# Two attentions on eight cores: heads masked on the queries in place of the keys, and the second attention's ring laid beside the first's operands, with its first four products and two shifts moved into the first's last run

## The chip, the cores and the metric

The kernel runs on the 8 cores of one Trainium2 chip, each core with a quarter of the rows of one of the two batches; the cores exchange nothing. The metric is the time of the slowest core in device microseconds, the median of several runs.

## What is computed

The input `x` is 2 x 1024 x 128. Four layers follow, each on the normalised input and each added to `x`: a causal differential attention, a routed feed-forward layer, an attention across 16 heads within every token, and the same feed-forward layer again. What matters here, shortened:

```python
# first attention: 32 half heads of width 4, T = 1024, causal
att = softmax(where(causal, (q * hd**-0.5) @ k.T / sqrt(hd), -inf))
att = att[:, :, 0] - lambda_full * att[:, :, 1]
x = x + (rms_norm(att @ v) * gamma * 0.8) @ w_proj
x = x + ffn(layernorm(x))
# second attention: per token, H = 16 heads; C x C scores of channels, C = 64, causal
scores = Q[..., :, None] * K[..., None, :]          # b s h q k
w = softmax(where(k <= q, scores, -inf))
x = x + einsum(w, V) @ Wo + bo
x = x + ffn(layernorm(x))
```

## The kernel before

**Layout.** A core owns 256 tokens, two tiles of 128. It computes keys and values of all 1024 tokens of its batch itself (`phase_a1`), then the first attention (`phase_first`), then the second (`phase_second`). Each of these is a block of its own: no engine begins with the next one before all have left the last. Engines meet at semaphores alone; the order on each engine is the order in the code.

**The first attention.** The 32 half heads are taken four at a time: 8 groups x 2 tiles = 16 *runs*. A run of the first tile has 4 blocks of 128 keys, one of the second tile 8: 96 blocks in all. Code of the second tile counts its blocks as *steps* 0 to 63 (`now(s)`), so run 13 is steps 40 to 47, run 14 is 48 to 55 and run 15 is 56 to 63. Queries and keys are split in three bfloat16 parts, spread over 96 rows of the operands `rq` and `rk` (six pairs of parts, 16 rows each); rows 96 to 107 carry the negated row maxima (`M_ROW`), the rows after them the masks of later blocks (`B_ROW`). To tell four half heads apart in one operand, the keys are multiplied with a column of zeros and ones for each head (`pad`, from `rk_all` into `rk`, 96 x 512 at a time, 4 for a run's tile): 19 on VectorE, 23 on ScalarE, 22 on GpSimd.

For a run g there is this chain. TensorE makes scores of a block for the maxima (`maximum_scores`, an *item* of 128 queries x 4 heads x 128 keys in one of three PSUM banks), VectorE reduces them (`maximum`), and after the last block joins the maxima (`a_negm`). GpSimd splits these in three parts (`split`, five small operations), TensorE turns them into rows (`maximum_rows`), and VectorE copies them to the queries' operand (`add_rows`). Then TensorE makes the scores again, keys on the rows (`scores`), ScalarE takes exp (`a_ex`), TensorE multiplies with the values (`values`) and ScalarE copies the output once a run (`copy_o`, in the second block of the next run). `items_at(g, at)` lists which items stand at a block; those of run g + 2 stand in run g:

```python
            if g + 1 < RUNS and at == (4 if blocks_of(g) == NB else 2):
                here.append(("rows", g + 1, 0))
            if g + 2 < RUNS:
                each = blocks_of(g + 2) // blocks_of(g)
                here += [("max", g + 2, u) for u in range(at * each, (at + 1) * each)]
```

Between the blocks of the second tile lies the rest of the first tile's work (`side`): heads joined, feed-forward, normalisation, then the second attention's keys (steps 44 and 47), keys by head (50, 55), scans over them (51, 56), the queries (60) and the products of the scans' extremes with the queries (61).

**The second attention.** For each tile it goes through 24 chunks, each 4 keys x up to 32 queries x 16 heads (2048 elements a partition, the odd ones from 256 up). A chunk is multiplied by VectorE (`multiply`, L1230, four chunks ahead) into `p_ring` (8 slots), shifted by its maximum on GpSimd (`shift`, L1321), exp on ScalarE (L1373), multiplied with the values by VectorE (L1279) into `ev_ring`, and both rings are added up by TensorE with transposing products (L1420). The second tile's heads and feed-forward layer lie between the first chunks: VectorE waits there for products of TensorE and small steps of ScalarE.

## Time and profile before

| | |
|---|---|
| median of 3 runs | 315.65 us (315.39 to 315.88) |
| the profiled execution | 316.46 us |
| its span on the slowest core (core 6) | 314.4 us; the others 312.0 to 313.5 us |
| TensorE busy | 258.6 us, 82% |
| VectorE busy | 270.2 us, 86% |
| ScalarE busy | 160.5 us, 51% |
| GpSimd busy | 215.1 us, 68% |

The span is from the first to the last instruction of a core; the execution's own time is 2.1 us longer. Busy time is a mean over stages: the first attention runs from about 24 to 125 us, the second from there to the end.

### The profile page before, as it was taken

To read this page: it belongs to the slowest core of one execution; us is meant where nothing else is said; L and a number is where in the kernel's file an instruction comes from. 1 tells how busy PE (TensorE), PEld (TensorE's weight loads), DVE (VectorE), ACT (ScalarE), POOL (GpSimd) and SP (SyncE) were. 2 spreads that over 40 slices of the span, in tenths; PEclk is the share of its full clock that TensorE was granted. 3 is DMA by queue.
4 is the path that set the end of the run, shared out by engine and by line. 5 is a ranking of instruction groups with operands and counts; after the bars stand their busy time and mean duration, and the time that the engine had idled before them with its cause. 6 is when DMAs were issued, how large, how long until landed. Compare 5 with 4: busy or idle time off the path is not lost.

```text
span 314.4 us, 6766 instructions; the slowest of 8 cores (312.0 to 314.4 us)
## 1 busy us (share of the span) xinstructions
PE 258.6 (82%) x2720; PEld 199.0 (63%) x2720; DVE 270.2 (86%) x395; ACT 160.5 (51%) x288; POOL 215.1 (68%) x166
## 2 busy tenths in 40 slices
PE   0817788888999998477898999998788987989972
PEld 0611455454666556166887688787687975978971
DVE  2757999999899846978999999999999999999922
ACT  2333776456776655163667553554553454356422
POOL 3001266679985110899999999676999999999600
...
GB/s 183 191 121 97 138 27 254 87 2 3 5 3 2 2 2 0 2 0 0 4 0 2 0 2 0 2 0 1 2 0 3 0 2 0 2 0 0 10 0 8
DMA packets 6222, 9.12 MB, mean 29 GB/s; under 512 B 3056, under 2 KB 5008, under 8 KB 5808
## 3 DMA queue, kind: packets, MB, share of 16 engines
...
q8 instruction: 21, 0.34, 0.5%
...
## 4 chain that ended last, share of the span: by engine, by line
DVE 28%; PE 18%; issue 11%; ACT 2%; DVEq 0%; POOL 0%; POOLq 0%
PE ps L1420 14%; DVE b_ev_ring L1279 14%; DVE b_p_ring L1230 11%; PE ps L619 2%; ACT b_p_ring L1373 1%; PE ps L1437 1%; PE ps L620 1%; PE ps L579 0%; DVE s_bn L479 0%; DVE s_g L558 0%; DVE b_low L665 0%; DVE b_m L664 0%; PE ps L514 0%; DVE s_oh L432 0%; PE ps L505 0%
## 5 line engine op out<-in xcount | busy, mean ns | idle before, releaser
L1321 POOL TENSOR_TENSOR b_p_ring<-b_p_ring,b_m 128x2048 f32<-128x2048 f32 (+7 forms) x48 | 156.3, 3290 | 7.4 <-DVE b_p_ring L1230 7.2
L1373 ACT ACTIVATE b_p_ring<-b_p_ring 128x2048 f32<-128x2048 f32 (+7 forms) x48 | 66.3, 1409 | 44.7 <-POOL b_p_ring L1321 44.7
L1420 PE MATMUL ps<-k_first,b_ev_ring 128*128 128x128 f32 (+3 forms) x576 | 73.4, 279 | 10.3 <-DVE b_ev_ring L1279 10.1
L1230 DVE TENSOR_TENSOR b_p_ring<-ps,b_key 128x2048 f32<-128x2048 f32 (+7 forms) x48 | 79.3, 1658 | 0.7 <-PEq L676 0.7
L1279 DVE TENSOR_TENSOR b_ev_ring<-b_p_ring,ps 128x2048 f32<-128x2048 f32 (+7 forms) x48 | 78.9, 1653 | 0.7 <-ACT b_p_ring L1373 0.7
L1420 PE MATMUL ps<-k_first,b_p_ring 128*128 128x128 f32 (+3 forms) x576 | 73.6, 279 | 4.9 <-ACT b_p_ring L1373 4.9
L1420 PEld LDWEIGHTS ps<-k_first,b_ev_ring 128*128 128x128 f32 (+3 forms) x576 | 63.9, 138 | 15.2 <-DVE b_ev_ring L1279 13.5
L1420 PEld LDWEIGHTS ps<-k_first,b_p_ring 128*128 128x128 f32 (+3 forms) x576 | 64.2, 138 | 8.6 <-ACT b_p_ring L1373 5.7
L1034 DVE TENSOR_REDUCE a_blocks_max<-ps 128x4 f32<-128x512 f32 x96 | 62.1, 683 | 4.9 <-PE ps L838 2.1
L1021 ACT ACTIVATE a_ex<-ps 128x512 f32<-128x512 f32 (+1 forms) x96 | 44.5, 488 | 31.9 <-PE ps L884 23.4
L838 PE MATMUL ps<-rk,rq 128*128 128x512 bf16 x80 | 31.0, 400 | 10.3 <-DVE rk L1046 8.6
L782 POOL TENSOR_SCALAR rk<-rk_all,k_small 96x512 bf16<-96x512 bf16 x22 | 34.3, 1566 | 1.1
L772 POOL CAST a_mrows<-a_negm 128x4 bf16<-128x4 f32 x48 | 9.4, 196 | 36.2 <-DVE a_negm L1039 34.2
L880 PE MATMUL ps<-rq,rk 128*128 128x128 bf16 (+3 forms) x384 | 32.4, 208 | 0.2
L880 PEld LDWEIGHTS ps<-rq,rk 128*128 128x128 bf16 x384 | 23.0, 98 | 12.3 <-ACT a_ex L1021 2.2
L894 PE MATMUL ps<-a_ex,v 128*32 128x128 f32 (+3 forms) x768 | 25.2, 250 | 2.0 <-ACT o_all L971 1.9
L894 PEld LDWEIGHTS ps<-a_ex,v 128*32 128x32 f32 x768 | 17.8, 109 | 10.8 <-issue 4.8
L619 PE MATMUL ps<-k_wqkv,b_xt 128*128 128x512 f32 x32 | 17.2, 619 | 0.6 <-DVE b_p_ring L1230 0.2
L977 ACT ACTIVATE rk<-rk_all,k_small 96x512 bf16<-96x512 bf16 x23 | 16.1, 712 | 2.9 <-DMA rk_all<-rows_k 2.9
L838 PEld LDWEIGHTS ps<-rk,rq 128*128 128x128 bf16 x80 | 7.9, 100 | 13.4 <-issue 9.5
L669 POOL TENSOR_TENSOR b_m<-b_low,b_m 128x512 f32<-128x512 f32 x4 | 5.1, 1282 | 13.4 <-POOLq L676 11.5
L884 PE MATMUL ps<-k_halves 128*128 128x128 bf16 x64 | 14.0, 220 | 0.0
...
## 6 DMA issues: line engine op xcount, KB each, us to landing
...
```

The lines of the kernel that those rows point to most:

```text
L619: nc.tensor.matmul(bank, self.xt[:, it], k["wqkv"][:, i, cols], start=True, stop=False)
L782: nc.gpsimd.tensor_scalar(into, of, scale, None, ALU.mult).then_inc(pool_padded.sem, 1)
L838: nc.tensor.matmul(dst, rq[:, n, t * P:(t + 1) * P], rk[:, n, :, u * P:(u + 1) * P], start=True, stop=True).then_inc(item_psum.sem, 1)
L880: last = nc.tensor.matmul(dst[:, hh * w:(hh + 1) * w], rk[:, n, hh, kb * P:(kb + 1) * P], rq[:, n, t * P + lo:(t + 1) * P], start=hh == 0, ...
L894: last = nc.tensor.matmul(ps[32 * hh:32 * hh + 32, O_BANK, lo:P], v1[:, kb, 2 * n + hh // 2:2 * n + hh // 2 + 2, :].rearrange("p n c -> p ...
L1021: nc.scalar.activation(ex[:, e % EX_SLOTS, :, 0:w], src, ACT.Exp).then_inc(exp_done.sem, 1)
L1034: nc.vector.tensor_reduce(blocks_max[:, g % 2, u], item_bank(i).rearrange("p (h c) -> p h c", h=4), X, ALU.max).then_inc(item_taken.sem, 1)
L1230: nc.vector.tensor_tensor(chunk(p_ring, c), over_rows(ps[:, Q_BANK], c), over_queries(key[:, buf, j0:j0 + ROWS, :], c), ALU.mult).then_inc ...
L1279: nc.vector.tensor_tensor(chunk(ev_ring, c), chunk(p_ring, c), over_queries(values(c), c), ALU.mult).then_inc(ev_done.sem, 1)
L1321: nc.gpsimd.tensor_tensor(pc, pc, over_rows(m[:, half].rearrange("p i h -> p (i h)"), c), ALU.subtract).then_inc(shifted.sem, 1)
L1373: nc.scalar.activation(pc, pc, ACT.Exp).then_inc(exp_done.sem, 1)
L1420: last = nc.tensor.matmul(ps[0:width, bank, b // IB * P:(b // IB + 1) * P], rows[:, r, b:hi].rearrange("p i h -> p (i h)"), k["ident"][:], ...
```

## The change

**Masks.** The keys' operand keeps one copy without heads (`rk`, 8 groups x 1024), and the queries get one for each head (`rq_heads`, 8 x 4 x 256). A mask is now over 128 queries. VectorE and ScalarE make those of run 0, two heads each; GpSimd makes all others, four heads in one operation of 96 x 512 (`mask`), mask g + 3 behind the split of run g. The scores are one product for all four heads (keys stationary, 4 x w queries moving), the block maxima four (queries of a head stationary, 128 keys moving), a diagonal item 16 in place of 4, and turned maxima 4 narrow ones in place of one. The copy of these rows goes from VectorE to ScalarE, ahead of the exp of a run's last block. The constant rows are loaded in four transfers in place of nine, and run 0's and the others' stand apart.

**Items.** Turned rows of run g + 1 stand ahead of the scores of run g's last block, and each block of the second tile carries one maximum: in its first half those of run g + 1, in its second those of run g + 2. Runs 6 and 7 have six maxima each in place of eight, and run 14 has four in place of none.

**Ring.** `p_ring` moves to the object that both attentions share. The first attention's exps lie in its slots 4 and 5, and three tiles of the phase before it in slots 4 to 6. The keys of the second attention move to steps 43 and 45, keys by head to 47 and 51, scans to 48 and 52, queries to 55, products of extremes to 56. The first four products stand at steps 58 to 61, and GpSimd does the first addition of extremes and two shifts behind its last split.

```diff
+def constant_rows(sp, a, rk, rq_heads, chunk, loaded):
+
+    g0, g1 = CHUNKS[chunk]
+    sp.dma_start(rk[M_ROW:, g0:g1], a["rk_rows"].unsqueeze(1).broadcast_to([P - M_ROW, g1 - g0, T])).then_inc(loaded, 16)
+    sp.dma_start(rq_heads[M_ROW:, g0:g1].rearrange("p n h q -> p n (h q)"),
+                 a["rq_rows"].unsqueeze(1).broadcast_to([P - M_ROW, g1 - g0, 4 * OWN])).then_inc(loaded, 16)
...
-            if g + 1 < RUNS and at == (4 if blocks_of(g) == NB else 2):
+            if g + 1 < RUNS and at == blocks_of(g) - 1:
                 here.append(("rows", g + 1, 0))
-            if g + 2 < RUNS:
-                each = blocks_of(g + 2) // blocks_of(g)
-                here += [("max", g + 2, u) for u in range(at * each, (at + 1) * each)]
+            if g < 6:
+                here.append(("max", g + 2, at))
+            elif g == 6:
+                here += [("max", 8, u) for u in ((0, 1), (2,), (3, 4), (5,))[at]]
+            elif g == 7:
+                here += [("max",) + one for one in (((8, 6), (8, 7)), ((9, 0),), ((9, 1), (9, 2)), ((9, 3),))[at]]
+            elif at < 4 and g + 1 < RUNS:
+                here.append(("max", g + 1, at + 4))
+            elif at >= 4 and g + 2 < RUNS:
+                here.append(("max", g + 2, at - 4))
...
-            def pad(p, hh):
-
-                pool.wait_ge(keys_spread[spread_of(p)], SPREAD)
-                into, of, scale = padded(p, hh)
-                nc.gpsimd.tensor_scalar(into, of, scale, None, ALU.mult).then_inc(pool_padded.sem, 1)
+            def mask(g):
+
+                t, n = tile_of(g), group_of(g)
+                pool.wait_ge(queries_spread[spread_of(g)], SPREAD)
+                nc.gpsimd.tensor_tensor(rq_heads[0:M_ROW, n, :, t * P:(t + 1) * P],
+                                        rq[0:M_ROW, n, t * P:(t + 1) * P].unsqueeze(1).broadcast_to([M_ROW, 4, P]),
+                                        k["head_b"][0:M_ROW, :].unsqueeze(2).broadcast_to([M_ROW, 4, P]), ALU.mult).then_inc(pool_masked.sem, 1)
...
+            mask(1)
 
             for g in range(RUNS):
                 split(g)
...
-                for p, hh in POOL_PADS[PADS_DONE[g - 1] if g else 0:PADS_DONE[g]]:
-                    pad(p, hh)
+                for later in ((2, 3) if g == 0 else (g + 3,)):
+                    if later < RUNS:
+                        mask(later)
+            for c in range(SHIFTED_BEFORE):
+                second.pool_shift(pool, 0, c)
+            pool.wait_ge(second.shifted.sem, second.shifted.at(0, SHIFTED_BEFORE))
...
-                    nc.tensor.matmul(dst, rq[:, n, t * P:(t + 1) * P], rk[:, n, :, u * P:(u + 1) * P], start=True, stop=True).then_inc(item_psum.sem, 1)
+                    for hh in range(4):
+                        last = nc.tensor.matmul(dst[:, hh * P:(hh + 1) * P], rq_heads[:, n, hh, t * P:(t + 1) * P], rk[:, n, u * P:(u + 1) * P],
+                                                start=hh == 0, stop=hh == 3, skip_group_check=True)
+                    last.then_inc(item_psum.sem, 1)
...
-                for hh in range(4):
-                    last = nc.tensor.matmul(dst[:, hh * w:(hh + 1) * w], rk[:, n, hh, kb * P:(kb + 1) * P], rq[:, n, t * P + lo:(t + 1) * P],
-                                            start=hh == 0, stop=not crossed and hh == 3, skip_group_check=True)
+                last = nc.tensor.matmul(dst.rearrange("p (h w) -> p h w", w=w), rk[:, n, kb * P:(kb + 1) * P], rq_heads[:, n, :, t * P + lo:(t + 1) * P],
+                                        start=True, stop=not crossed, skip_group_check=True)
...
+                    if at == blocks_of(g) - 1 and g + 1 < RUNS:
+                        add_rows(g + 1)
                     act.wait_ge(st_psum.sem, e + 1)
...
-                if now(51):
+                if now(48):
                     second.vector_scans(dve, 0, 0, bank)
+                if now(52):
+                    second.vector_scans(dve, 0, 1, bank)
                 if now(56):
-                    second.vector_scans(dve, 0, 1, bank)
-                if now(61):
                     second.vector_maxima(dve, 0, 0, bank)
+                for c in range(AHEAD):
+                    if now(58 + c):
+                        second.vector_product(dve, 0, c, bank)
...
-            multiply(0, 0, 0, True)
             for part in range(2):
                 small.vector_heads(dve, 1, part, (side_bank, side_bank2)[part])
             small.vector_pairs(dve, 1)
-            multiply(0, 0, 1, True)
             small.vector_mean_squares(dve, 1)
-            multiply(0, 0, 2, True)
             small.vector_scale(dve, 1, side_bank)
-            multiply(0, 0, 3, True)
             all_tiles(tile)
```

VectorE at the end of the first attention, before: the last maxima of run 15 (`a_blocks_max`, joined in `a_negm`), two scans of keys by head, rows of run 15, two more scans, extremes times queries (`b_m`, `b_low`), and behind the change of parts the first product into the ring.

```order
L1034 TENSOR_REDUCE a_blocks_max<-ps 128x4 x4
L1039 TENSOR_REDUCE a_negm<-a_blocks_max 128x4
L642 SCALAR_TENSOR_TENSOR b_kmax<-k_halves,ps 128x512
L643 SCALAR_TENSOR_TENSOR b_kmin<-k_halves,ps 128x512
L1056 CAST rq<-ps 32x128
L642 SCALAR_TENSOR_TENSOR b_kmax<-k_halves,ps 128x512
L643 SCALAR_TENSOR_TENSOR b_kmin<-k_halves,ps 128x512
L664 SCALAR_TENSOR_TENSOR b_m<-ps,b_kmax 128x512
L665 SCALAR_TENSOR_TENSOR b_low<-ps,b_kmin 128x512
L676 UNCONDITIONAL_BRANCH
L1221 UNCONDITIONAL_BRANCH
L1230 TENSOR_TENSOR b_p_ring<-ps,b_key 128x2048
```

The same place of the changed kernel; the branches are the change of parts there too.

```order
L661 SCALAR_TENSOR_TENSOR b_kmax<-k_halves,ps 128x512
L662 SCALAR_TENSOR_TENSOR b_kmin<-k_halves,ps 128x512
L1119 TENSOR_REDUCE a_blocks_max<-ps 128x4 x3
L1124 TENSOR_REDUCE a_negm<-a_blocks_max 128x4
L661 SCALAR_TENSOR_TENSOR b_kmax<-k_halves,ps 128x512
L662 SCALAR_TENSOR_TENSOR b_kmin<-k_halves,ps 128x512
L683 SCALAR_TENSOR_TENSOR b_m<-ps,b_kmax 128x512
L684 SCALAR_TENSOR_TENSOR b_low<-ps,b_kmin 128x512
L709 TENSOR_TENSOR b_p_ring<-ps,b_key 128x2048
L709 TENSOR_TENSOR b_p_ring<-ps,b_key 128x256
L709 TENSOR_TENSOR b_p_ring<-ps,b_key 128x2048
L709 TENSOR_TENSOR b_p_ring<-ps,b_key 128x512
```

The first scans now stand ahead of three maxima of run 15 and their join, and four products stand ahead of the change of parts.

GpSimd from the first attention's last split on, before: the end of that split (`a_mrows`), the change of parts, then the addition of the extremes and the shifts.

```order
L775 TENSOR_TENSOR a_negm<-a_negm,a_mrows 128x4
L772 CAST a_mrows<-a_negm 128x4
L676 UNCONDITIONAL_BRANCH
L1313 UNCONDITIONAL_BRANCH
L669 TENSOR_TENSOR b_m<-b_low,b_m 128x512
L1321 TENSOR_TENSOR b_p_ring<-b_p_ring,b_m 128x2048
L1321 TENSOR_TENSOR b_p_ring<-b_p_ring,b_m 128x256
L1321 TENSOR_TENSOR b_p_ring<-b_p_ring,b_m 128x2048
```

And of the changed kernel:

```order
L840 CAST a_mrows<-a_negm 128x4
L688 TENSOR_TENSOR b_m<-b_low,b_m 128x512
L718 TENSOR_TENSOR b_p_ring<-b_p_ring,b_m 128x2048
L718 TENSOR_TENSOR b_p_ring<-b_p_ring,b_m 128x256
L725 UNCONDITIONAL_BRANCH
L1340 UNCONDITIONAL_BRANCH
L718 TENSOR_TENSOR b_p_ring<-b_p_ring,b_m 128x2048
```

The addition and two shifts have gone ahead of the change of parts.

TensorE in a run of the second tile, before: values (L894), scores of four heads (L880), an item (L838), and the run's diagonal item (L841 and four strips, L844).

```order
L880 MATMUL ps<-rq,rk 128x32 x4
L884 MATMUL ps<-k_halves 128x128
L841 MATMUL ps<-k_halves 128x512
L844 MATMUL ps<-rk,rq 32x512 x4
L894 MATMUL ps<-a_ex,v 32x128 x4
L894 MATMUL ps<-a_ex,v 32x96 x4
L880 MATMUL ps<-rq,rk 128x128 x4
L566 MATMUL ps<-k_first,s_down 32x128
L838 MATMUL ps<-rk,rq 128x512
L880 MATMUL ps<-rq,rk 128x128 x4
```

And of the changed kernel, from a run's first steps to its diagonal item (L912 and L916) and the scores behind it; the exps carry the ring's name there.

```order
L957 MATMUL ps<-rq_heads,rk 128x512
L907 MATMUL ps<-rk,rq_heads 128x128 x4
L957 MATMUL ps<-rq_heads,rk 128x512
L578 MATMUL ps<-k_small,s_xnT 128x128
L583 MATMUL ps<-k_wu,s_downT 128x128
L912 MATMUL ps<-k_halves 128x512
L916 MATMUL ps<-rk,rq_heads 32x128 x16
L971 MATMUL ps<-b_p_ring,v 32x128 x8
L957 MATMUL ps<-rq_heads,rk 128x512
```

One product of 512 columns stands for four of 128 in the scores, four of 128 for one of 512 in an item, and 16 strips for four in the diagonal one, which has moved from a run's last block to its middle.

## Rows read from the trace of the kernel before

**Rows 1.** Busy time by stretch: length, each engine's busy us (instructions), granted clock, DMA.

```profile
31.00:79.00 48.00, 39.57 (x665) 24.48 (x665) 45.36 (x104) 29.72 (x72) 30.79 (x68) 0.99 0.36 86
79.00:103.00 24.00, 23.38 (x413) 15.06 (x411) 21.75 (x52) 17.36 (x50) 17.42 (x25) 1.00 0.01 3
103.00:125.00 22.00, 21.10 (x342) 12.19 (x340) 13.43 (x20) 13.34 (x31) 1.91 (x10) 1.00 0.01 1
130.00:141.00 11.00, 6.52 (x28) 5.40 (x29) 9.25 (x10) 5.91 (x12) 11.00 (x5) 0.53 0.01 1
145.30:180.00 34.70, 29.54 (x228) 26.25 (x227) 34.53 (x29) 21.05 (x24) 34.55 (x9) 0.95 0.01 1
180.00:213.00 33.00, 33.00 (x249) 26.88 (x248) 32.29 (x25) 15.68 (x13) 27.60 (x11) 1.00 0.00 1
```

The engines stand in the order TensorE products, TensorE weight loads, VectorE, ScalarE, GpSimd.

**Rows 2.** Groups of VectorE from 31 to 79 us: busy us, mean ns, idle before.

```profile
L1034 DVE TENSOR_REDUCE a_blocks_max<-ps 128x4 f32<-128x512 f32 x54 | 34.8, 683 | 0.6
L1046 DVE TENSOR_SCALAR rk<-rk_all,k_small 96x512 bf16<-96x512 bf16 x12 | 4.5, 377 | 0.0
L1052 DVE CAST rq<-ps 32x128 bf16<-32x128 f32 x7 | 2.1, 297 | 0.2
```

**Rows 3.** TensorE in order of time, end of run 11, start of run 12: start, us, what.

```profile
94.72 0.40 PE L844 MATMUL ps<-rk,rq 96*32 96x512 bf16 x4
94.95 0.56 PE L894 MATMUL ps<-a_ex,v 128*32 128x128 f32 x16
95.44 0.40 PE L880 MATMUL ps<-rq,rk 128*128 128x128 bf16 x4
...
95.78 0.38 PE L838 MATMUL ps<-rk,rq 128*128 128x512 bf16 x1
96.00 0.39 PE L880 MATMUL ps<-rq,rk 128*128 128x128 bf16 x4
96.22 0.38 PE L838 MATMUL ps<-rk,rq 128*128 128x512 bf16 x1
96.53 0.38 PE L894 MATMUL ps<-a_ex,v 128*32 128x64 f32 x16
96.84 0.34 PE L880 MATMUL ps<-rq,rk 128*128 128x128 bf16 x3
```

**Rows 4.** Groups of GpSimd, shapes apart, over the span.

```profile
L1321 POOL TENSOR_TENSOR b_p_ring<-b_p_ring,b_m 128x2048 f32<-128x2048 f32 x20 | 91.2, 4565 | 3.0 <-DVE b_p_ring L1230 2.8
L782 POOL TENSOR_SCALAR rk<-rk_all,k_small 96x512 bf16<-96x512 bf16 x22 | 34.3, 1566 | 1.1
...
L772 POOL CAST a_mrows<-a_negm 128x4 bf16<-128x4 f32 x48 | 9.4, 196 | 36.2 <-DVE a_negm L1039 34.2
```

**Rows 5.** ScalarE's copies of the output of run 0 and run 5.

```profile
37.29 0.25 ACT L971 COPY o_all<-ps 128x128 f32<-128x128 f32 x1
...
58.27 0.27 ACT L971 COPY o_all<-ps 128x128 f32<-128x128 f32 x1 [0.41 <-PE ps L894]
```

**Rows 6.** Groups of ScalarE from 10 to 20 us: a copy from PSUM into bfloat16.

```profile
L263 ACT CAST rows_k<-a_ps_k 128x512 bf16<-128x512 f32 x2 | 1.2, 586 | 2.4 <-PE a_ps_k L317 2.4
```

**Rows 7.** The first scores in order of time.

```profile
30.90 0.61 PE L880 MATMUL ps<-rq,rk 128*128 128x128 bf16 x4
```

**Rows 8.** VectorE's scans as a group, over the span.

```profile
L642 DVE TENSOR_TENSOR_SCAN b_kmax<-k_halves,ps 128x512 f32<-128x512 bf16 x4 | 4.9, 1214 | 3.0 <-PE ps L620 3.0
```

**Rows 9.** The change from the first to the second attention, in order of time.

```profile
120.95 1.08 PE L619 MATMUL ps<-k_wqkv,b_xt 128*128 128x512 f32 x2
121.96 0.39 PE L620 MATMUL ps<-bias,ones 3*128 3x512 bf16 x1
125.08 2.29 DVE L1230 TENSOR_TENSOR b_p_ring<-ps,b_key 128x2048 f32<-128x2048 f32 x1 [0.66 <-PEq L676]
135.05 3.67 PE L1420 MATMUL ps<-k_first,b_p_ring 128*128 128x128 f32 x16 [1.01 <-ACT b_p_ring L1373]
142.78 0.20 DVE L519 TENSOR_TENSOR s_pr<-ps,k_small 128x36 f32<-128x36 f32 x1 [2.77 <-PE ps L514]
```

309 lines of the change are left out of this document (150 added, 159 removed).

## The prediction

> **What bounds the kernel now.** I read the busy time by stretch first [rows 1]. From 31 to 79 us VectorE works 45.4 of 48 us while TensorE works 39.6: VectorE sets the pace of the first attention's first tile and of the second tile's first run and a half. From 79 to 103 TensorE works 23.4 of 24 and takes over. From 103 to 125 TensorE works 21.1 of 22, VectorE only 13.4 and GpSimd 1.9. The second attention is different: from 145.3 to 180 VectorE (34.5 of 34.7) and GpSimd (34.6 of 34.7) are both full, and from 180 to 213 TensorE is (33.0 of 33). A gain in the first attention is therefore worth what VectorE, then TensorE lose of it, and after about 145 us nothing in the change touches the work: the second attention simply starts earlier or later.
>
> What VectorE does from 31 to 79 [rows 2]: 54 maxima 34.8 us, 12 masks of keys 4.5, rows of maxima copied 2.1 (seven, and two more of the same size behind them). What TensorE pays [rows 3]: four products of 128 columns go from 96.00 to 96.22, one of 512 from 95.78 to 96.00, so both are 0.22; the four narrow strips of a diagonal block 0.23 (94.72 to 94.95); 16 products by values 0.31 (96.53 to 96.84), 19 ns apart.
>
> **Scores and maxima.** The scores go from four products to one and the block maxima from one to four. By [rows 3] both are 0.22 either way: nothing, in 96 and 80 blocks. The 16 diagonal items go from 4 narrow products of 512 columns to 16 of 128. Four strips run side by side, so I take 0.23 as before. The nearest row for 16 products in strips is 0.31, that is 0.08 more each; the group before it (94.95, next scores 0.49 later) would be 0.26 more. The bounds are 0 and 16 x 0.26 = 4.2 us; I take the lower, since the array's columns are the same number. The Trainium skill ("TensorE: Matmul & The Clock Gate", section "Wait — 56ns, not 53.3ns?") says that starts of matmuls never come closer than about 25 ns; by that rule 16 take 0.40 and the 16 items cost 2.7 us more. The trace does not agree for products in different strips, with 19 ns [rows 3], and I keep to the row. The rows of maxima turn in four products, not one: 3 x 0.056 = 0.17 a run, no cover in TensorE's stretches.
>
> **VectorE and ScalarE.** VectorE loses the key masks (4.5) and nine copies of rows (2.7) before 79 us, and four maxima fall later (2.5), because each block now has one maximum. Its 45.4 becomes 35.7. TensorE's 39.6 gains 9 x 0.17 and loses 4 x 0.22: 40.2, now the larger. The 48 us can therefore not fall below 40.2; I allow 0.9 for waits between engines and take 41.1, **6.9 us less**. Run by run this is 4.20 now ((58.27 - 37.29)/5) [rows 5] against some 3.4. ScalarE takes over the row copies, 32 x 512: at the nearest row, 0.59 [rows 6], a run costs it 0.6 in place of two key masks or one. Its exp of the last block waits behind that copy. I count this at nothing, since ScalarE is busy 29.7 of 48 [rows 1]; without that cover it would be 0.1 to 0.4 a run.
>
> **GpSimd.** Its 22 key masks of 1.57 us go [rows 4]; 15 query masks come, each over 96 x 512 with two inputs. No row shows one. Bounds: a quarter of a shift, 4.57/4 = 1.1, and a key mask, 1.57. I take 1.5, nearer to the second, because the type is the same. With the five steps of the split at 0.2 each and what lies between them, some 1.2 together, this is 2.7 in a run of 3.4: hidden. But the masks stand in one queue with the split: behind a mask wait the split, TensorE's turned rows, ScalarE's copy and the next scores. From a mask of 2.2 us on GpSimd sets the run.
>
> **The start.** The first scores run at 30.90 [rows 7]. Ahead of them VectorE has seven key masks of 0.38 [rows 2], three of them (1.1) before the first maximum, four between maxima. Now there are two query masks of a quarter of the columns on each of two engines (0.5 in all). The constant rows shrink from 2.2 MB to 1 MB by their shapes, and SP issues four loads in place of nine, so the keys, queued behind them, may land earlier. Bounds: 0, if the queries come no sooner and the new masks eat what the old ones gave, and 2.5 (2.7 of masks, and 0.3 to 0.5 of issue, less 0.5); I take **1.7 less**. In the second tile until run 13, four runs at 0.17 TensorE: **0.7 more**.
>
> **The end of the first attention.** Call A the end of the product that makes the queries: 121.96 + 0.39 = 122.35 now [rows 9]. It moves from step 60 to 55 of the second tile. Ahead of it TensorE is spared five blocks without maxima, 0.6 each (scores 0.22, half a group of values 0.25, mask and change over 0.1; [rows 3]), 3.0; but it has the four postponed maxima (1.2) and two wider turns (0.3). And VectorE now has its last maxima and scans in one another's way: the first two scans, 1.21 each [rows 8], follow the fifth maximum of run 15 and end some 4.3 us behind the product of keys by head (two maxima of 0.64 as they arrive, then the scans), while TensorE has 2.6 of other work: the second such product waits 1.7. The next scans stand behind three maxima and the join, and A waits about 0.9. Together **1.1 more**.
>
> Before, the next part opens at 125.08, A + 2.7 [rows 9]; VectorE's two steps of maxima and the change of parts lie in that. Now no engine may enter it until the first product (2.29 [rows 9]), GpSimd's first shift (4.57 [rows 4]) and its second (an eighth of that, 0.6) are done too: A + 10.2. **7.5 more.** TensorE and ScalarE, done with run 15 at about A + 5.2, stand for 5 us; VectorE for 2.5.
>
> **The head start.** What was bought with that is four products (5.6 us of VectorE) and two shifts. Before, 17.7 us pass from 125.08 to the routing logits at 142.78, for which VectorE waited 2.77 [rows 9]; from there product 6 and shift 6 follow and both engines are full. In the first 10.0 of them (to 135.05) five products, 7.9 us, fill VectorE, and its small steps on heads the other 2.1. The same stretch now: those small steps go to ScalarE and back twice with nothing between them; I estimate 4.6, then product 4 to 6.9. TensorE's two products for values, 1.4 each (120.95 to 122.35), run at half clock after its rest, 5.2 with its heads ahead of them, so the turned heads come to ScalarE at 7.6 and its first exp ends at 9.5. Then adding up at full clock, half of the 3.67 of now, 1.9; transposes and second exp 1.1; 20 more and the routing 2.5: logits at 15.0. **2.7 less.** That a rest costs the clock is in [rows 1]: granted 0.53, the lower level of 1.2 GHz, from 130 to 141, behind a pause, and the 16 transposes at 135.05 took 3.67 [rows 9].
>
> **The sum:** -1.7 - 6.9 + 0.7 + 1.1 + 7.5 - 2.7 = -2.0 us. The profiled execution took 316.46 (span 314.4); the median of the runs is 315.65. So the profiled execution should take about 314.5 and the median be about **313.6 us**.
>
> **Rivals.**
> - *The head start pays.* If TensorE is back at 2.4 GHz when the second attention opens, the logits come at 12.3, not 15.0; without the waits of the first tile (0.9) and half of those at the scans (1.3) besides, 310.9 to 308.7, middle 309.9. For it: TensorE works on until run 15's end. Against: the 5 us of rest.
> - *Half clock all through.* Then the logits come 17.7 behind the opening, as now, and the head start is worth nothing: -2.0 + 2.7 = +0.7, 316.3. For it: [rows 1], 0.53 over eleven microseconds with TensorE busy in 6.5 of them. The Trainium skill ("TensorE: Matmul & The Clock Gate", section "HAM oscillation — how this bites in real kernels") says that a kernel whose TensorE rests between bursts restarts every burst at half rate, which speaks for this case.
> - *Diagonal strips don't overlap fully*: 4.2 more, 317.8. For it the 0.49 in [rows 3]; against it 0.31 there, and the equal column count.
> - *GpSimd is the new bound: slower.* The place is the first tile, the mechanism the mask ahead of each split. It decides from a mask of 2.2 us; at twice a key mask (3.1) a run takes 4.3, the gain of runs 1 to 5 (4.3) is gone: +2.3, 318.0. It comes out slower than before. For it: two broadcast inputs. Against: shifts have one too and cost 1.1 for as many elements.
>
> **How the numbers follow.** Forecast 0.40, head start pays 0.24, half clock 0.14, strips 0.10, GpSimd 0.12. The range takes in the bounds of the start, the waits and the mask: 309.0 to 317.8 leaves out the ends of the first and last rivals. The likeliest case alone runs from 312 to 315. A measurement tells about 0.2% (0.6 us). Faster: forecast 0.37, head start 0.24, one hundredth of the rest: 0.62. Same: 0.03 and parts of half clock and strips: 0.16. Slower: GpSimd 0.12 and the remaining 0.10: 0.22.
>
> **What the profile will show.** Runs 1 to 5 at 3.3 to 3.6 us (copies of the output on ScalarE apart by that); GpSimd's mask at 1.1 to 1.6; TensorE, not VectorE, full between 31 us and the end of run 9; 16 strips of a diagonal in 0.23 to 0.31; run 13 starting about 8 us earlier; a wait of TensorE before the second scan's product; TensorE idle some 5 us before the second attention opens, the clock low there; four products and two shifts ahead of that opening, which comes near 125.8. The prediction is wrong if runs stay near 4 us, or if the opening comes before 121 or after 129.

## The result, and the profile after

The changed kernel takes 317.97 us (median of 4 runs, 317.67 to 318.08) against 315.76 for the kernel before in the same comparison: ratio 1.0069, 95% interval 1.0052 to 1.0087. It is slower by 0.7% where 313.6 us and faster were forecast, and it lies 0.2 us outside the range of 309.0 to 317.8. The profiled execution took 318.08 us with a span of 316.3.

To see where the time went I cut the span at ScalarE's copies of the output of runs 0, 8, 12 and 15. The table holds medians over the eight cores, since the slowest core alone misleads at the start; all kernels of the experiments stand in it too, to be used below.

| kernel | start to run 0's copy | to run 8's | to run 12's | to run 15's | to the end | span |
|---|---|---|---|---|---|---|
| before | 35.79 | 40.22 | 26.56 | 20.44 | 189.81 | 312.94 |
| changed | 35.02 | 35.79 | 27.85 | 24.81 | 191.69 | 315.28 |
| e1_masks_alone | 34.55 | 35.79 | 27.85 | 23.09 | 189.39 | 310.57 |
| e2_new_steps | 34.72 | 35.79 | 27.85 | 24.81 | 189.29 | 312.42 |
| e3_no_shift | 34.27 | 35.79 | 27.85 | 24.81 | 189.14 | 311.91 |
| e4_two_products | 34.77 | 35.79 | 27.85 | 24.81 | 188.04 | 311.03 |
| e5_one_turn_vector | 34.10 | 39.41 | 29.81 | 22.92 | 189.62 | 315.41 |
| e6_one_turn_scalar | 34.59 | 36.30 | 28.55 | 22.92 | 189.61 | 311.92 |
| e7_later | 34.44 | 35.80 | 27.85 | 23.03 | 187.88 | 308.99 |
| e8_old_items | 34.29 | 37.38 | 27.95 | 20.86 | 189.70 | 310.26 |
| e9_turn_behind | 34.52 | 35.23 | 27.85 | 23.09 | 189.82 | 310.36 |
| e10_one_turn_late | 34.21 | 37.24 | 27.12 | 21.23 | 187.98 | 307.92 |
| e11_loads_in_pieces | 34.24 | 36.16 | 28.53 | 22.92 | 189.57 | 311.33 |
| e12_both | 34.58 | 36.80 | 27.12 | 21.23 | 188.23 | 308.05 |

The first tile gained 4.4 us and the start 0.8; the second tile gave back 1.3 up to run 12's copy and 4.4 behind it, and the second attention 1.9.

The busy time by stretch of the changed kernel, slowest core, columns as in [rows 1]:

```profile
31.00:79.00 48.00, 44.98 (x876) 31.37 (x874) 40.26 (x85) 30.53 (x74) 21.01 (x63) 0.99 0.28 75
79.00:103.00 24.00, 23.66 (x424) 15.90 (x413) 19.91 (x46) 18.03 (x49) 5.07 (x17) 1.00 0.01 3
103.00:125.00 22.00, 19.59 (x267) 9.88 (x265) 15.70 (x18) 11.12 (x26) 4.73 (x12) 0.92 0.01 1
125.10:129.30 4.20, 0.03 (x1) 0.06 (x1) 1.45 (x2) 0.00 (x0) 3.71 (x3) 0.78 0.00 0
129.30:134.90 5.60, 5.60 (x14) 2.66 (x14) 3.31 (x10) 0.80 (x3) 5.60 (x2) 0.55 0.00 0
```

From 31 to 79 VectorE has 7.7 us free now and TensorE is the busier engine: the bound moved as the prediction said. The fourth row is new: 4.2 us in which TensorE does nothing, and ScalarE nothing, while GpSimd works 3.7. Behind it TensorE works at half clock (0.55).

The groups that answer to [rows 2], [rows 4] and [rows 6] (the first from 31 to 79 us, the next two from 20 to 130, the last from 31 to 110), busy us, mean ns, idle before:

```profile
L1119 DVE TENSOR_REDUCE a_blocks_max<-ps 128x4 f32<-128x512 f32 x54 | 35.3, 685 | 6.5 <-PE ps L907 4.0 <-PE ps L916 2.3
...
L850 POOL TENSOR_TENSOR rq_heads<-rq,k_halves 96x512 bf16<-96x512 bf16 x15 | 15.5, 1039 | 2.0 <-DMA rq<-rows_q 1.0
L840 POOL CAST a_mrows<-a_negm 128x4 bf16<-128x4 f32 x48 | 9.6, 200 | 58.5 <-DVE a_negm L1124 56.4
...
L1062 ACT CAST rq_heads<-ps 32x512 bf16<-32x512 f32 x14 | 8.1, 578 | 5.0 <-PE ps L923 4.9
```

VectorE stands idle 6.5 us ahead of its maxima, 6.3 of them for TensorE, where it stood 0.6. The query mask takes 1.04 us, below both a key mask (1.57) and my 1.5, and GpSimd waits 56 us for VectorE's joins: it bounds nothing in the first attention.

TensorE in order of time, two pieces that answer to [rows 3]: a diagonal item among values, and the turned rows of the maxima.

```profile
101.10 0.39 PE L912 MATMUL ps<-k_halves 128*128 128x512 bf16 x1
101.42 0.41 PE L916 MATMUL ps<-rk,rq_heads 96*32 96x128 bf16 x16
101.65 0.61 PE L971 MATMUL ps<-b_p_ring,v 128*32 128x128 f32 x16
...
105.33 0.39 PE L907 MATMUL ps<-rk,rq_heads 128*128 128x128 bf16 x4
105.64 0.40 PE L923 MATMUL ps<-k_halves,a_mrows 128*32 128x128 bf16 x4
105.97 0.23 PE L957 MATMUL ps<-rq_heads,rk 128*128 128x128 bf16 x1
```

The 16 narrow products take 0.23, like the four before. The four turned rows take 0.33 (105.64 to 105.97), and the block item ahead of them 0.31 (105.33 to 105.64), where the same item ahead of a score takes 0.22.

Output copies of run 0 and run 5 ([rows 5]) and the first scores ([rows 7]) on the slowest core:

```profile
34.96 0.27 ACT L1051 COPY o_all<-ps 128x128 f32<-128x128 f32 x1
...
54.17 0.27 ACT L1051 COPY o_all<-ps 128x128 f32<-128x128 f32 x1
```

```profile
29.28 0.61 PE L957 MATMUL ps<-rq_heads,rk 128*128 128x512 bf16 x1
```

A run is (54.17 - 34.96)/5 = 3.84 us, against 4.20 before and 3.4 forecast.

The change of parts, in order of time, in answer to [rows 8] and [rows 9]: TensorE's wait for a scan, the end of the queries, VectorE's maxima and products, GpSimd's shifts, the opening on TensorE, the first adding up, the logits.

```profile
111.91 1.13 PE L638 MATMUL ps<-k_wqkv,b_xt 128*128 128x512 f32 x2 [1.51 <-DVE b_kmin L662]
...
119.22 1.04 DVE L683 SCALAR_TENSOR_TENSOR b_m<-ps,b_kmax 128x512 f32<-128x512 f32 x1 [1.88 <-PE ps L639]
120.18 1.04 DVE L684 SCALAR_TENSOR_TENSOR b_low<-ps,b_kmin 128x512 f32<-128x512 f32 x1
121.13 5.42 DVE L709 TENSOR_TENSOR b_p_ring<-ps,b_key 128x2048 f32<-128x2048 f32 x4
...
123.57 5.20 POOL L718 TENSOR_TENSOR b_p_ring<-b_p_ring,b_m 128x2048 f32<-128x2048 f32 x2 [0.91 <-DVE b_p_ring L709]
...
129.27 1.94 PE L424 MATMUL ps<-k_first,o_all 128*128 128x128 f32 x8 [4.83 <-PEq L725]
...
137.70 3.63 PE L1438 MATMUL ps<-k_first,b_p_ring 128*128 128x128 f32 x16 [1.32 <-ACT b_p_ring L1391]
...
144.67 0.20 DVE L523 TENSOR_TENSOR s_pr<-ps,k_small 128x36 f32<-128x36 f32 x1 [2.16 <-PE ps L518]
```

The queries' product ends at A = 119.1, the next part opens at 129.3 = A + 10.2, and the logits come 15.4 behind the opening. Both distances are those of the prediction (A + 10.2, 15.0). But A is only 3.2 earlier than before (2.6 by the medians over the cores, 120.85 to 118.26), where 6.8 were forecast.

### The profile page after: what moved, and what is told of

It is laid out like the page before. It is cut to its first block, busy times and chain, and to the rows that moved or that the text cites. A ratio compares the mean times of both kernels' runs of the same rounds, so it can differ in the third digit from the quotient of the medians.

```text
span 316.3 us, 7081 instructions; the slowest of 8 cores (312.8 to 316.3 us)
## 1 busy us (share of the span) xinstructions
PE 264.8 (84%) x2912; PEld 207.1 (65%) x2912; DVE 263.0 (83%) x362; ACT 158.4 (50%) x283; POOL 196.5 (62%) x159
## 4 chain that ended last, share of the span: by engine, by line
DVE 25%; PE 21%; issue 10%; ACT 2%; DVEq 0%; POOL 0%; POOLq 0%
PE ps L1438 15%; DVE b_ev_ring L1310 14%; DVE b_p_ring L709 9%; PE ps L638 3%; PE ps L639 1%; ACT b_p_ring L1391 1%; PE ps L1455 1%; PE ps L424 1%; PE ps L583 0%; DVE s_bn L483 0%; DVE s_g L562 0%; DVE b_low L684 0%; DVE b_m L683 0%; PE ps L518 0%; DVE x_all L588 0%
## 5 line engine op out<-in xcount | busy, mean ns | idle before, releaser
L1438 PE MATMUL ps<-k_first,b_ev_ring 128*128 128x128 f32 (+3 forms) x576 | 71.5, 274 | 10.4 <-DVE b_ev_ring L1310 10.1
L1438 PEld LDWEIGHTS ps<-k_first,b_ev_ring 128*128 128x128 f32 (+3 forms) x576 | 62.1, 135 | 15.4 <-DVE b_ev_ring L1310 13.9
L1110 ACT ACTIVATE b_p_ring<-ps 128x512 f32<-128x512 f32 (+1 forms) x96 | 44.7, 490 | 26.2 <-PE ps L961 20.3
L907 PE MATMUL ps<-rk,rq_heads 128*128 128x128 bf16 x320 | 32.1, 230 | 5.4 <-DVE rq_heads L1196 5.4
L957 PE MATMUL ps<-rq_heads,rk 128*128 128x512 bf16 (+1 forms) x96 | 32.4, 345 | 0.6 <-ACT rq_heads L1062 0.6
L907 PEld LDWEIGHTS ps<-rk,rq_heads 128*128 128x128 bf16 x320 | 23.4, 103 | 11.5 <-issue 6.8
L971 PE MATMUL ps<-b_p_ring,v 128*32 128x128 f32 (+3 forms) x768 | 26.6, 257 | 1.0 <-ACT o_all L1051 0.6
L971 PEld LDWEIGHTS ps<-b_p_ring,v 128*32 128x32 f32 x768 | 17.3, 111 | 6.0 <-issue 2.3
L638 PE MATMUL ps<-k_wqkv,b_xt 128*128 128x512 f32 x32 | 18.5, 661 | 2.1 <-DVE b_kmin L662 1.5
L850 POOL TENSOR_TENSOR rq_heads<-rq,k_halves 96x512 bf16<-96x512 bf16 x15 | 15.5, 1039 | 2.0 <-DMA rq<-rows_q 1.0
L957 PEld LDWEIGHTS ps<-rq_heads,rk 128*128 128x128 bf16 x96 | 9.4, 98 | 9.4 <-issue 2.2
L1062 ACT CAST rq_heads<-ps 32x512 bf16<-32x512 f32 x16 | 9.2, 578 | 11.3 <-PE ps L923 11.2
```

Of the source, the lines that this page charges most:

```text
L638: nc.tensor.matmul(bank, self.xt[:, it], k["wqkv"][:, i, cols], start=True, stop=False)
L850: nc.gpsimd.tensor_tensor(rq_heads[0:M_ROW, n, :, t * P:(t + 1) * P], rq[0:M_ROW, n, t * P:(t + 1) * P].unsqueeze(1).broadcast_to([M_ROW, ...
L907: last = nc.tensor.matmul(dst[:, hh * P:(hh + 1) * P], rq_heads[:, n, hh, t * P:(t + 1) * P], rk[:, n, u * P:(u + 1) * P], start=hh == 0, ...
L957: last = nc.tensor.matmul(dst.rearrange("p (h w) -> p h w", w=w), rk[:, n, kb * P:(kb + 1) * P], rq_heads[:, n, :, t * P + lo:(t + 1) * P] ...
L971: last = nc.tensor.matmul(ps[32 * hh:32 * hh + 32, O_BANK, lo:P], v1[:, kb, 2 * n + hh // 2:2 * n + hh // 2 + 2, :].rearrange("p n c -> p ...
L1110: nc.scalar.activation(ex[:, e % EX_SLOTS, :, 0:w], src, ACT.Exp).then_inc(exp_done.sem, 1)
```

## Experiments

In all of them the interval is that of the ratio to the kernel before, which each comparison timed again (medians 315.72 to 316.18).

### Is it the head start? Four parts of it taken away

**e1_masks_alone** takes the head start back and puts the steps at their old places. It keeps the masks on the queries, and with them the new order of the items, ScalarE's copy of the rows, the four loads of constants and the exps in the ring, so it is more than the masks by themselves; e8 below takes the order of the items back as well. Its edit to the changed kernel, e2's and e3's being parts of it:

```diff
-AHEAD, SHIFTED_BEFORE = 4, 2
+AHEAD, SHIFTED_BEFORE = 4, 0
...
-            for c in range(SHIFTED_BEFORE):
-                second.pool_shift(pool, 0, c)
...
-                for c in range(AHEAD):
-                    if now(58 + c):
-                        second.vector_product(dve, 0, c, bank)
...
-            dve.wait_ge(second.product.sem, second.product.at(0, AHEAD))
+            dve.wait_ge(second.m_step.sem, second.m_step.at(0, 2))
...
-                if now(55):
+                if now(60):
                     pe.wait_ge(second.scan_done.sem, second.scan_done.at(0, 4))
```

(and the keys at 44 and 47, the keys by head at 50 and 55, the scans at 51 and 56, the maxima at 61; products 0 to 3 between VectorE's small steps in the second attention).

> The changed kernel without its head start and with the steps at their old places (keys 44 and 47, keys by head 50 and 55, scans 51 and 56, queries 60, maxima 61): the masks on the queries alone. Theory 1 (the masks pay, the two shifts and the earlier steps cost it back): run 12's output copy near 99.3 us as in the changed kernel (104.1 before), queries' product done near 118.5, opening 2.7 later, routing logits 17.7 after that at 139: time about 312.2. Theory 2 (the second tile's last runs eat the gain by themselves, by the wider turn of the rows of maxima and TensorE's full queue): about 315, as before. Theory 3 (the start is no earlier, and all is noise of one profile): 315.8.

Measured: 313.97 us (313.66 to 314.27), ratio 0.9933 (0.9920 to 0.9946). Faster than before by 0.7%. The masks pay; the head start and the earlier steps cost some 4 us. The time lies between theory 1 and theory 2, and each is true in part: the 1.8 us by which it misses theory 1's 312.2 lie in the second tile, where run 12 to run 15 takes 23.09 us in the table, 2.65 more than before.

**e2_new_steps** takes the same head start away but keeps the steps at their new places.

> The changed kernel with the steps at their new places but without the head start: products 0 to 3 and all shifts in the second attention again. Theory 1 (the wait for the shifts costs): the next part opens at the end of run 15, near 124, instead of 129.3; logits 17.7 later at 141.7: time about 315.0, 3 less than the changed kernel; and above e1_masks_alone by what the earlier steps cost, some 2.5. Theory 2 (the head start is worth what it costs): as the changed kernel, 318. A third: if steps placed earlier cost nothing, this equals e1_masks_alone.

Measured: 315.32 us, ratio 0.9988 (0.9964 to 1.0012). The earlier steps alone cost 1.4 us over e1, all of it behind run 12 (24.81 against 23.09).

**e3_no_shift** keeps the four products and drops the two shifts (the first two pieces of the diff above).

> The changed kernel with its four products ahead but no shift ahead (the two shifts are the first work of GpSimd in the second attention). Theory 1 (what is behind the shifts is held up by them): opening at the end of the fourth product, 126.6 instead of 129.3, logits 15.4 later at 142: 315.3. Theory 2 (GpSimd's shifts are what the second attention waits for): its first shift starts 3 us later, and the time is 3 us longer or the same, 318 to 321.

Measured: 315.49 us, ratio 0.9979 (0.9967 to 0.9991). As theory 1 has it, and 2.5 to 2.8 us less than the changed kernel: the two shifts ahead of the change of parts cost more than the earlier steps do. Against e2 the four products bring nothing.

**e4_two_products** has products 0 and 1 ahead and no shift:

```diff
-                for c in range(AHEAD):
+                for c in range(2):
                     if now(58 + c):
...
-            dve.wait_ge(second.product.sem, second.product.at(0, AHEAD))
+            dve.wait_ge(second.product.sem, second.product.at(0, 2))
...
             small.vector_mean_squares(dve, 1)
+            multiply(0, 0, 2, True)
             small.vector_scale(dve, 1, side_bank)
+            multiply(0, 0, 3, True)
```

> The changed kernel with two products ahead in place of four and no shift ahead (products 2 and 3 between VectorE's small steps as before). Theory 1: opening at the end of the second product, 124.9, when TensorE and ScalarE are just done with run 15 and TensorE has rested under 1 us: logits 15.4 to 17 later, at 140.3 to 141.9: 313.6 to 315.2. Theory 2 (shifts or products decide): no better than e3_no_shift.

Measured: 313.93 us, ratio 0.9937 (0.9918 to 0.9955): 1.4 less than e2, 1.6 less than e3. The openings of e3 and e4 on TensorE, from the slowest core of each:

```profile
126.42 0.95 PE L424 MATMUL ps<-k_first,o_all 128*128 128x128 f32 x4 [2.63 <-PEq L725]
```

```profile
126.22 1.07 PE L424 MATMUL ps<-k_first,o_all 128*128 128x128 f32 x8 [0.64 <-PEq L725]
```

With two products the part opens 0.6 us after TensorE's last work, with four 2.6 after it. How far behind the opening the logits come differs between the cores of one execution (12.9 to 15.6 us in the changed kernel), so one core of each kernel doesn't tell what the products bring. The medians over the eight cores do:

| kernel | ahead of the opening | run 15's copy to the opening | opening to the logits | sum |
|---|---|---|---|---|
| before | nothing | 0.58 | 17.44 | 18.02 |
| e2_new_steps | nothing | 0.58 | 17.05 | 17.63 |
| e4_two_products | two products | 0.58 | 15.76 | 16.34 |
| e3_no_shift | four products | 2.57 | 14.97 | 17.54 |
| changed | four products, two shifts | 4.76 | 15.32 | 20.08 |

From the logits to the end each of these kernels needs the same 171.6 us. Two products bring 1.3 us and cost nothing. The other two bring 0.8 more and cost 2.0 of waiting. The two shifts cost another 2.2 of waiting and bring nothing.

### The order of the last steps

**e7_later** is e4 with the second keys by head two steps later, because TensorE stood 1.51 us for the scan at 111.91:

```diff
-                if now(51):
+                if now(53):
                     second.pe_keys_by_head(pe, 0, 1, bank)
-                if now(55):
+                if now(56):
                     pe.wait_ge(second.scan_done.sem, second.scan_done.at(0, 4))
...
-                if now(52):
+                if now(53):
                     second.vector_scans(dve, 0, 1, bank)
-                if now(56):
+                if now(57):
                     second.vector_maxima(dve, 0, 0, bank)
                 for c in range(2):
-                    if now(58 + c):
+                    if now(59 + c):
```

> e4_two_products (313.93 us) with the second product of keys by head at step 53 in place of 51, the second scans at 53, the queries at 56, the maxima at 57 and the two products at 59 and 60. Theory 1 (TensorE's wait of 1.5 us for the first scans is a loss, and the fall of the clock behind it on some cores another): the wait goes, run 15 ends 1.2 us sooner, the second product no later: 312.5 to 313.2. Theory 2 (the queries' product and what hangs on it, not run 15's end, sets the opening): 313.9 or up to 0.5 more.

Measured: 312.47 us, ratio 0.9885 (0.9859 to 0.9911), 1.5 less than e4. TensorE's waits between 100 us and the opening, first in e4, then in e7 (what waited, for what, us in total, times, longest):

```profile
PE ps L638 <- DVE b_kmin L662: 1.7, 2, 1.5
PE ps L920 <- POOL a_mrows L840: 0.6, 1, 0.6
```

```profile
PE ps L920 <- POOL a_mrows L840: 1.2, 1, 1.2
PE ps L424 <- PEq L725: 0.9, 1, 0.9
```

The wait for the scan is gone, and run 12 to 15 takes 23.03 in place of 24.81, as with the steps at their old places: the 1.7 us that the earlier steps cost went with that wait.

### Why a run of the first tile takes 3.84 us and not 3.4

TensorE's busy time between the copies of runs 0 and 8, before and changed (slowest core), and in the changed kernel on a core with the median length:

```profile
37.29:77.51 40.22, 33.77 (x563) 20.51 (x563) 38.31 (x89) 24.25 (x61) 27.55 (x57) 1.00 0.26 77
```

```profile
34.96:71.48 36.52, 33.50 (x655) 23.55 (x654) 30.83 (x65) 22.85 (x56) 16.82 (x51) 1.00 0.30 83
...
35.12:70.90 35.78, 33.15 (x655) 23.42 (x654) 30.82 (x65) 22.85 (x55) 16.83 (x51) 1.00 0.29 86
```

My floor for this stretch (40.2 of 48 us, so 33.7 of 40.2) was 0.5 us too high. What I allowed for waits, 0.9 in 48 us, is 2.6 in 35.8. The two largest of TensorE's waits from 31 to 73 us are (slowest core, and the same on core 4):

```profile
PE ps L923 <- POOL a_mrows L840: 1.7, 5, 0.9
PE ps L957 <- ACT rq_heads L1062: 0.6, 1, 0.6
```

**e9_turn_behind** puts the turn of the rows behind the last scores of a first-tile run:

```diff
-                    if here and here[0][0] == "rows":
+                    if here and here[0][0] == "rows" and g >= GROUPS:
...
-                    if at == blocks_of(g) - 1 and g + 1 < RUNS:
+                    if at == blocks_of(g) - 1 and GROUPS <= g < RUNS - 1:
                         add_rows(g + 1)
...
                     nc.scalar.activation(ex[:, e % EX_SLOTS, :, 0:w], src, ACT.Exp).then_inc(exp_done.sem, 1)
+                    if at == blocks_of(g) - 1 and g < GROUPS:
+                        add_rows(g + 1)
```

> e1_masks_alone (313.97 us) with the turn of the next run's rows of maxima, in the first tile, behind the last scores of a run in place of ahead of them, and ScalarE's copy behind that exp. Theory 1 (a run takes 3.84 and not 3.4 us because TensorE waits for GpSimd's split, up to 0.9 a run, and for nothing else): runs 1 to 5 fall to some 3.55, all of the first tile gains 1.5 to 2.4: 311.6 to 312.5. Theory 2 (the chain diagonal, maximum, join, split, turn, copy, next scores is as long as the run): the wait only moves to the next run's first scores, behind the copy: 314, or up to 1 more.

Measured: 313.15 us, ratio 0.9896 (0.9874 to 0.9917), 0.8 less than e1; a run 3.75 in place of 3.84, the stretch 35.23 in place of 35.79. The sign is theory 1's, the size a third of it. On core 4 the waits by name add up to the 2.6 us of the changed kernel: 1.7 for the split, 0.6 for ScalarE's copy of the rows, 0.3 for the joined heads. On the same core of e9 they are 1.8 of 2.1 us:

```profile
PE ps L920 <- POOL a_mrows L840: 1.0, 2, 0.8
PE ps L954 <- ACT rq_heads L1059: 0.6, 1, 0.6
```

So the later turn hides 0.7 us of the wait for the split; 1.0 of it and the wait for the copy stay.

**e8_old_items** puts the maxima back in the order of before (`("max", g + 2, u)` for `each` of a run's blocks).

> e1_masks_alone (313.97 us) with the maxima in the old order, one or two a block two runs ahead in place of the staggered order that puts four off. Theory 1 (putting off moves TensorE's work from a stretch in which VectorE sets the pace to one in which TensorE does): runs 1 to 5 as before at 3.84, runs 6 to 8 longer by up to 2.5 us (VectorE), runs 12 to 14 shorter by 0.9: 313.1 to 315.6, no more than 0.3% from e1. Theory 2 (the masks made TensorE the bound in the first tile too): the order makes no difference, 313.97 within 0.6.

Measured: 313.50 us, ratio 0.9904 (0.9882 to 0.9926), 0.5 less than e1, which is within the intervals. The table shows the exchange: 1.6 us more in the first tile, 2.2 less behind run 12, where the changed order puts four maxima. What the change takes out of the first tile by this order comes back in the second.

### What the four turned rows cost

**e5_one_turn_vector** and **e6_one_turn_scalar** turn the rows in one product and mask them by head in the copy, on VectorE or ScalarE. The edit of e6 to e1 (the operand of the turn shrinks to one copy as well):

```diff
...
-                for hh in range(4):
-                    last = nc.tensor.matmul(dst[M_ROW:, hh * P:(hh + 1) * P], mrows[:, hh, :], k["ident_b"][:], start=hh == 0, stop=hh == 3,
-                                            skip_group_check=True)
-                return last
+                return nc.tensor.matmul(dst[M_ROW:, 0:P], mrows[:], k["ident_b"][:], start=True, stop=True)
...
-                nc.scalar.copy(rq_heads[M_ROW:, group_of(g), :, tile_of(g) * P:(tile_of(g) + 1) * P],
-                               src[M_ROW:].rearrange("p (h q) -> p h q", h=4)).then_inc(rows_added.sem, 1)
+                for hh in range(4):
+                    last = nc.scalar.activation(rq_heads[M_ROW:, group_of(g), hh, tile_of(g) * P:(tile_of(g) + 1) * P], src[M_ROW:, 0:P],
+                                                ACT.Copy, scale=k["head_rows"][M_ROW:, hh:hh + 1])
+                last.then_inc(rows_added.sem, 1)
```

> e1_masks_alone (313.97 us) with the rows of maxima turned in one product of 128 columns in place of four, and the heads' mask put on them by VectorE (one operation over 32 x 512 from PSUM) in place of ScalarE's copy. Theory 1 (TensorE sets the pace and the four products cost it 0.37 us a run, 0.27 in themselves and 0.1 ahead of them): runs 8 to 15 gain 0.37 each, 2.6 together; in the first tile VectorE gets 0.6 a run more where it worked 30.8 of 36.5 us, so only 0 to 1.5 there: 309.9 to 311.4. Theory 2 (the chain join, split, turn, copy sets the run, not TensorE's work): the run stays 3.84 us in the first tile and 6.96 in the second: 314 or more.

> The same single turn, but the mask is put on by ScalarE in four copies of 128 columns with a scale (some 0.25 us each, 1.0 in place of 0.58). Theory 1: TensorE gains 0.37 us in each of 15 runs, 5.5 at most; as VectorE keeps its slack, 308.5 to 311. Theory 2 (the chain through the copy sets the run): the copy is 0.4 longer and the turn 0.3 shorter, no change: 314.

Measured: e5 320.72 us, ratio 1.0150 (1.0121 to 1.0179); e6 318.49 us, ratio 1.0056 (1.0029 to 1.0083). Both miss theory 1. In e5 the copy stands in VectorE's queue among maxima, and TensorE's first scores of a run wait for it, on the slowest core 5.6 us in eight waits between 30 and 122 us, on the others 5.3 to 5.9:

```profile
PE ps L951 <- DVE rq_heads L1115: 5.6, 8, 1.2
```

In e6 the cores fall in two groups. On five, runs 1 to 5 take some 18.5 us against 19.2, so a gain is there, 0.14 a run; but runs 8 to 12 take 0.7 more: the longer copy at block 7 stands just ahead of the next run's scores, and from 70 to 100 us TensorE waits for it 1.1 us on core 0, where e1 shows no such wait. Over the whole these five cores span 310.6 to 312.2 us, no less than e1's (308.8 to 312.1). On three cores TensorE stands still once, for 2.6, 3.4 and 3.7 us, with nothing to wait for in the program. Core 4, in order of time:

```profile
49.20 0.38 PE L965 MATMUL ps<-b_p_ring,v 128*32 128x64 f32 x16
53.01 0.37 PE L951 MATMUL ps<-rq_heads,rk 128*128 128x256 bf16 x1 [3.43 <-issue]
```

The DMA queues from 40 to 50.4 us (packets, MB, share of 16 engines) show what differs, first core 4, then core 0, which does not stall:

```profile
q1 hardware_dynamic: 809, 1.61, 51.9%
q14 instruction: 1, 0.01, 0.5%
```

```profile
q1 hardware_dynamic: 779, 1.12, 41.3%
q8 instruction: 1, 0.02, 1.1%
q14 instruction: 1, 0.01, 0.8%
```

The load of instructions on queue 8 that core 0 made at 42.8 comes on the three stalled cores only at 50.0 to 50.5; on the five others it came at 42.8 to 46.2. Between lies the 2.5 MB load of the second attention's weights, issued at 43.4.

**e11_loads_in_pieces** cuts these loads:

```diff
-            for name in LARGE:
-                sp.dma_start(k[name][:], a[name]).then_inc(large_loaded.sem, 16)
+            for i in range(4):
+                sp.wait_ge(rows_added.sem, 3 + i)
+                sp.dma_start(k["wqkv"][:, i], a["wqkv"][:, i]).then_inc(large_loaded.sem, 16)
+            for n, name in enumerate(LARGE[1:]):
+                sp.wait_ge(rows_added.sem, 7 + n)
+                sp.dma_start(k[name][:], a[name]).then_inc(large_loaded.sem, 16)
```

> e6_one_turn_scalar (318.49 us) with the 2.5 MB of large loads, there issued in one burst near 43 us, cut in pieces of 0.5 MB, one a run from run 2 on. In e6 TensorE stood for 3.4 us at 49.5 on three of eight cores, with nothing to wait for in its program, and on these cores the page of instructions that the others fetched at 43 came only at 50.5, behind the burst. Theory 1 (the page's load stands behind the burst): no such stall on any core, c. 18.5 us for runs 1 to 5 on all of them, time 311.3 to 312.3. Theory 2 (another cause, such as the single turn's order): cores still stall, 316 to 319.

Measured: 317.14 us, ratio 1.0024 (0.9994 to 1.0054). In the profile one core of eight stalls, for 1.8 us:

```profile
PE ps L955 <- issue: 1.8, 1, 1.8
```

Three stalled cores of eight became one, with half the stall. That fits theory 1, but of the time only 1.3 us came back, not 6, which is within the intervals of e6 and e11, and one profile a kernel counts few cores. That the load of instructions stands behind other loads remains the likeliest cause, not a shown one. The times of e5 and e6 contain the stall, so what they say of the turn has to be read from the cores without it. Four cores of e5 have none, and they span 314.5 to 316.0 us, above all of e1's: there the copy's waits alone cost more than the turn saves.

### Toward a version that beats both

**e10_one_turn_late** is e7 with the old order of the maxima, e11's loads, and the single turn in the second tile alone, at block 4 of 8, four blocks ahead of the scores that need it.

> e7_later (312.47 us) with three more changes: maxima in the old order, the single turn with ScalarE's four masked copies in the second tile alone, there at block 4 in place of 7, and the large loads cut in pieces of 0.5 MB that start run by run. Theory 1 (in the second tile TensorE sets the pace, and the four turns cost it 0.37 us a run): 7 runs gain 2.6: 309.5 to 310.5. Theory 2 (the four copies on ScalarE hold up the scores, as runs 8 to 12 were 0.7 longer in e6_one_turn_scalar): 312.5 to 313.5.

Measured: 311.73 us, ratio 0.9856 (0.9830 to 0.9881). Runs 8 to 12 take 27.12 us where e8, with the same order of the maxima, takes 27.95: 0.21 a run where 0.37 were expected. Against e7 the old order of the maxima costs 1.4 in the first tile and gives back 1.8 behind run 12; the 0.7 us by which the whole is faster than e7 is within the intervals.

**e12_both** adds e9's edit for the first tile.

> e10_one_turn_late (311.73 us) with the turn of the first tile's rows behind the last scores, as in e9_turn_behind. Theory 1 (the waits for the split are there in the first tile whatever the order of the maxima; e9 gained 0.8): 310.9 to 311.3. Theory 2 (with the maxima in the old order VectorE, and not the split, holds the first tile's runs 6 and 7, and runs 1 to 5 gain 0.1 or nothing): 311.5 to 311.9.

Measured: 311.18 us, ratio 0.9854 (0.9831 to 0.9877). Theory 1's time, but the same ratio as e10 within the interval: the gain of 0.4 in the first tile's stretch (36.80 against 37.24) is below what the timing tells. e10 and e12 are 1.45% faster than the kernel before and 2.1% faster than the changed one.

## Why the prediction was wrong

The sum was -1.7 - 6.9 + 0.7 + 1.1 + 7.5 - 2.7. Step by step, with the medians over the cores:

- **The start, -1.7, failed.** Run 0's copy should have come 1.7 earlier, and by its part of the first tile's gain besides, 2.6 together; it comes 0.8 earlier. The first scores hardly come earlier. On the slowest cores it seems so (29.28 now, 30.90 in [rows 7]), but the way from a core's first instruction to run 0's copy differs by up to 2.4 us between the cores of the kernel before; by the medians the first scores come at 29.28 before and at 29.15 now. VectorE's masks of run 0 and the turn of its rows on one and the same core, 4, first before, then in the changed kernel:

```profile
21.41 0.88 DVE L1046 TENSOR_SCALAR rk<-rk_all,k_small 96x512 bf16<-96x512 bf16 x3 [1.71 <-DMA rk_all<-rows_k]
...
27.57 0.29 PE L857 MATMUL ps<-k_halves,a_mrows 128*128 128x128 bf16 x1
```

```profile
21.23 1.20 DVE L1196 TENSOR_SCALAR rq_heads<-rq,k_small 96x128 bf16<-96x128 bf16 x2 [1.01 <-DMA rq<-rows_q]
...
27.58 0.61 PE L923 MATMUL ps<-k_halves,a_mrows 128*32 128x128 bf16 x4 [1.40 <-POOL a_mrows L840]
```

  The masks begin 0.2 us sooner, but two query masks take 1.20 us where three key masks took 0.88 and 0.5 was in the sum. Behind them stand four maxima, the join and the split, which the change leaves as they were; I had counted four key masks between the maxima as part of that chain. So the start is at the lower bound of the prediction, 0, for the reason given with it: the new masks eat what the old ones gave.
- **The first tile, -6.9, is the right mechanism and mis-sized.** The bound moved to TensorE and its floor holds within 0.5 us; the term for waits between engines is the one that is off, 2.6 us in 36, not 0.9 in 48 (1.7 for the split, 0.6 for the copy of the rows). To run 8's copy 4.4 us were gained, where the step has 5.8.
- **The turned rows, +0.7, failed in size.** The four turns cost 0.27 more than the one did (0.33 against 0.06, 92.47 to 92.53 in the kernel before) and 0.1 on the product ahead of them: 0.37 a run in the trace, 0.17 in the sum. The second tile up to run 12 gives back 1.3 us, 0.32 a run, not about 0.5 in all. By e10 against e8 the single turn is worth 0.21 a run; what takes the rest stays open.
- **The end, +1.1, comes out in its total, in part by luck.** TensorE waits 1.51 us for the scan at step 51 (forecast 1.7), and e7 takes it away and gains 1.5 us. From run 12's to run 15's copy the changed kernel needs 4.4 more; by the prediction's own points it would be 4.1 (A moved by 1.1, and run 15's end from A + 2.2 to A + 5.2). But two of the terms are off, one each way: by e1 against e8 the four postponed maxima cost 2.2 us where the sum has 1.2, and the second wait, ahead of A, is 0.2 us in e4 where it has 0.9.
- **The ring, +7.5, is right; the head start's -2.7 is near, but by luck in its parts.** The part opens at A + 10.2, TensorE rests 4.8 us ahead of it, and the clock is low behind it. The logits come 15.4 behind the opening (forecast 15.0); by the medians the way to them shrinks by 2.1 us, 17.44 to 15.32. On that way the first exp ends 8.4 us behind the opening, where the sum has 9.5, but the adding up takes 3.63 us (137.70, above), where the sum has 1.9 at full clock: the granted clock was 0.50 from 137.7 to 141.1. First this exp on the slowest core, then the adding up on core 2 of the same execution:

```profile
135.73 1.91 ACT L1391 ACTIVATE b_p_ring<-b_p_ring 128x2048 f32<-128x2048 f32 x1
...
135.74 1.97 PE L1438 MATMUL ps<-k_first,b_p_ring 128*128 128x128 f32 x16 [1.32 <-ACT b_p_ring L1391]
```

  On core 2 the logits came 12.9 behind the opening, nearly the 12.3 of the rival in which the head start pays; on the seven others 14.4 to 15.6. The stretch from the opening to core 2's logits, on core 2 and on core 4, with a granted clock of 0.89 and of 0.64:

```profile
128.28:141.20 12.92, 10.57 (x58) 7.41 (x59) 8.73 (x17) 6.64 (x13) 11.59 (x4) 0.89 0.00 1
```

```profile
128.31:141.20 12.89, 10.67 (x34) 6.28 (x34) 8.59 (x15) 4.66 (x13) 11.01 (x4) 0.64 0.00 0
```

  e3 and the changed kernel put the two shifts at 2.5 us, and e2 against e3 shows that four products only pay for the wait that they cause. The rival of half clock all through, with logits 17.7 behind the opening, fell.
- **The diagonal strips** (0.23) and **the query mask** on GpSimd (1.04 us) were right; those two rivals fell. ScalarE's cover for the copy of the rows, counted at nothing, held but for one wait of 0.6 us. The row gives 16 strips in 0.23, 14 ns a start. By the rule of the Trainium skill ("TensorE: Matmul & The Clock Gate", section "Wait — 56ns, not 53.3ns?"), no starts closer than about 25 ns, it would be 0.40; the trace does not agree for products in different strips of columns.

The first three steps are off by 1.8, 1.4 and 0.8 us, together 4.0, and 313.6 + 4.0 is 317.6 where 317.97 was measured. I had seen the cost of the head start as larger than its gain by 4.8 and expected the masks to carry it. They do not: e1 gains 2 us with them and the new order of the items, and the earlier steps and the head start take 4.
